# Filling TensorE between attention groups: equal shares for all pairs of a unit, or shares by the pair's place

## The edit

Within a stage the filling is no longer dealt out evenly among the pairs. Each pair has a weight: 5 for the first pair of a unit, 2 for its last, 3 for those between. The cut after pair n is at the share of the weights up to it. A unit of quarter 0 has two pairs (5, 2), of quarter 1 four (5, 3, 3, 2), of quarter 2 six and of quarter 3 eight. The order of the filling items, their number, and those in `head` and `tail` stay.

```diff
@@ -325,6 +325,10 @@
             self.step()
         rest, end = fill[head:len(fill) - tail], fill[len(fill) - tail:]
         pairs = len(gs) // 2
+        share = []
+        for n in range(pairs):
+            u, i = self.groups[gs[2 * n]]
+            share.append(5 if i == 0 else 2 if i == 4 * self.units[u][1] + 2 else 3)
         done = 0
         for n in range(pairs):
             a, b = gs[2 * n], gs[2 * n + 1]
@@ -347,7 +351,7 @@
             if i == 4 * g + 2:
                 self.q_free = max(self.q_free, u + 1 + Q_SLOTS)
             self.put("p", a)
-            upto = len(rest) * (n + 1) // pairs
+            upto = len(rest) * sum(share[:n + 1]) // sum(share)
             part = rest[done:upto]
             done = upto
             self.step()
```

## What the kernel has to compute

```python
x = L0_attn_data                                   # (4, 4096, 1024), float32
qkv = einsum('btc,oc->bto', x, qkv_w) + qkv_b      # q, k, v in 16 heads of 64
att = softmax(where(causal, einsum('bhqd,bhkd->bhqk', q, k) / 8, -inf))
out = einsum('bhqk,bhkd->bhqd', att, v)            # back to (4, 4096, 1024)
x = layernorm(x + einsum('btc,oc->bto', out, out_w) + out_b)
H = gelu((x @ U1) @ V1 + b1)                       # rank 256, width 4096
x = layernorm(x + (H @ U2) @ V2 + b2)
```

## Baseline

| | |
|---|---|
| time, median of 3 runs | 2384.59 us (2384.44 to 2389.74) |
| profiled execution | 2379.46 us, span of its slowest core 2377.9 us |
| spans of the 8 cores | 2362.9 to 2377.9 us |
| TensorE (PE) busy | 2299.3 us, 97% |
| VectorE (DVE) busy | 1564.6 us, 66% |
| ScalarE (ACT) busy | 1046.0 us, 44% |
| GpSimd (POOL) busy | 149.9 us, 6% |
| mean granted TensorE clock of the cores | 0.992 to 0.997 |
| HBM | 121 GB/s over the span |

### One profiled run, no edit

One profiled execution on the slowest core, in us unless ns is written; L12 is line 12 of the kernel. 1 busy time (PEld: TensorE's weight loads), 2 busy tenths in 40 slices (PEclk: granted clock), 3 DMA queues, 4 the chain that ended last, 5 costly groups with the idle time before them and its releaser, 6 DMA issues.

```text
span 2377.9 us, 40596 instructions; the slowest of 8 cores (2362.9 to 2377.9 us)
## 1 busy us (share of the span) xinstructions
PE 2299.3 (97%) x14568; PEld 991.2 (42%) x14568; DVE 1564.6 (66%) x1525; ACT 1046.0 (44%) x1302; POOL 149.9 (6%) x124
## 2 busy tenths in 40 slices
PE   7799999999999999999999999999999999999997
PEld 3344444444443444444444444434434444444443
DVE  5235587688788888655567677889879744354343
ACT  4234355455455555433444445555545533322221
POOL 0000000000000000000000000011112211120110
PEclk9999999999999999999999999999999999999999
DMA  7975473265335331242532423344333342120120
GB/s 214 231 238 164 135 257 117 93 228 150 123 125 179 102 117 59 82 167 77 207 114 73 172 90 116 99 147 129 105 92 84 85 139 83 54 71 31 41 71 36
DMA packets 187171, 291.12 MB, mean 122 GB/s; under 512 B 43488, under 2 KB 122464, under 8 KB 185440
## 3 DMA queue, kind: packets, MB, share of 16 engines
q1 hardware_dynamic: 186976, 288.53, 38.9%
HBM read 196.21 MB, written 92.27 MB: 121 GB/s over the span
## 4 chain that ended last, share of the span: by engine, by line
PE 86%; DMA 5%; issue 3%; ACT 2%; DVE 2%; POOL 1%; SPq 1%; ACTq 0%; DVEq 0%; POOLq 0%
PE S L953 14%; PE F L829 10%; PE F L830 9%; PE F L831 9%; PE O L979 8%; PE O L986 8%; PE O L829 6%; PE O L831 5%; PE O L830 5%; PE S L829 3%; PE S L831 3%; PE S L830 3%; DMA stg<-x_fullT 1%; ACT arB L1208 1%; DMA arA<-x_scr 1%
## 5 line engine op out<-in xcount | busy, mean ns | idle before, releaser
L1208 ACT ACTIVATE arB<-S,mneg 128x1024 f32<-128x1024 f32 (+6 forms) x640 | 583.3, 965 | 489.1 <-PE S L953 283.1
L829 PE MATMUL F<-arA 128*128 128x512 bf16 x1064 | 407.7, 383 | 22.8 <-DVE arA L1235 16.0
L953 PE MATMUL S<-arB 64*128 64x512 bf16 (+7 forms) x3840 | 408.4, 341 | 16.2 <-ACT arB L1208 14.9
L830 PE MATMUL F<-arA 128*128 128x512 bf16 x1064 | 406.4, 382 | 0.0
L831 PE MATMUL F<-arA 128*128 128x512 bf16 x1064 | 405.9, 382 | 0.0
L1334 DVE TENSOR_TENSOR wsum<-wsum,arB 128x2048 f32<-128x2048 f32 x144 | 332.6, 2310 | 4.4 <-DVE wsum L1334 0.3
L1348 DVE TENSOR_TENSOR arB<-arB 128x2048 bf16<-128x2048 f32 x96 | 222.4, 2317 | 113.4 <-ACT arB L1208 113.3
L953 PEld LDWEIGHTS S<-arB 64*128 64x128 bf16 x3840 | 148.6, 94 | 290.8 <-issue 189.4
L979 PE MATMUL O<-arB 128*64 128x512 f32 (+4 forms) x1280 | 239.8, 496 | 0.0
L1301 DVE TENSOR_TENSOR totl<-wsum 128x512 bf16<-128x512 f32 x128 | 98.2, 775 | 188.3 <-ACT wsum L1129 183.5
L829 PE MATMUL O<-arA 128*128 128x512 bf16 x536 | 204.1, 381 | 16.1 <-DVE arA L1235 10.2
(11 more groups left out here) (123 smaller groups left out, 2363.1 us busy)
## 6 DMA issues: line engine op xcount, KB each, us to landing
arB<-ks_scr SPq DMA_DIRECT2D x80, 512.0 KB, 4.5
arB<-vs_scr SPq DMA_DIRECT2D x80, 512.0 KB, 5.8
xs_scr<-arA SPq DMA_DIRECT2D x48, 512.0 KB, 12.0
arA<-xs_scr SPq DMA_DIRECT2D x12, 2048.0 KB, 8.8
ks_scr<-arA SPq DMA_DIRECT2D x64, 256.0 KB, 2.6
vs_scr<-arA SPq DMA_DIRECT2D x64, 256.0 KB, 3.0
stg<-x_fullT SPq DMA_DIRECT2D x28, 512.0 KB, 11.1
qs_scr<-arA SPq DMA_DIRECT2D x32, 256.0 KB, 9.8
```

What stands on the lines that cost most here:

```text
L829: e.matmul(out, lh, rh, start=start, stop=False)
L830: e.matmul(out, lh, rl, start=False, stop=False)
L953: last = e.matmul(self.S[par][:, h, q0:512], kt[hp, a], qt[hp, b, q0:512], start=(a + b == 0), stop=(a == 1 and d < 0))
L1208: e.activation(out=self.p32[G % P_SLOTS][:, par, :, q0:512], in_=self.S[par][:, :, q0:512], func=AF.Exp, bias=self.mneg[:, u:u + 1], scale ...
```

## Measured

About level: a run takes 0.21% more time than it did.

| | before | after |
|---|---|---|
| time, median of 22 runs | 2388.27 us | 2392.3 us |
| ratio of after to before | | 1.0021, 95% interval 1.0013 to 1.0029 |
| profiled execution, span of its slowest core | 2379.46 us, 2377.9 us | 2392.75 us, 2391.2 us |
| TensorE, VectorE, ScalarE busy on that core | 2299.3, 1564.6, 1046.0 us | 2306.8, 1560.1, 1044.7 us |
| mean granted TensorE clock of the cores | 0.992 to 0.997 | 0.991 to 0.994 |

The account below looks back on a forecast made before the run. TensorE was taken to bound the kernel, with instructions unchanged and only its waits moving: 2384.6 - 5 us of waits removed + 1.5 us lost gives about 2381 us, 8 times in 10 between 2372 and 2391 us.

Parts of the forecast that it names:

- win 5 us and cost 1.5: Over the whole kernel: 5 us of TensorE waits removed, 1.5 us lost at the last stage's start, giving about 2381 us.
- What bounds the kernel: In the 32 attention units TensorE bounds, busy 60.00 of 60 us in a stretch of the stage with the longest units.
- 4 to 6 us of waits removed: Mostly at the last attention stage's start: fuller first pairs let VectorE and ScalarE catch up, removing 4 to 6 us.
- its stock: All TensorE waits for exponentials, whole kernel: 14.9 us in 23 waits, about all to be won, doubled at best by unlisted gaps.
- a part of that piece's wait be won back: Last stage's start: of about 4 us waited by the fourth output piece, later waits return part, leaving 1 to 2 us lost.
- two thirds more: In a unit's first pair: two thirds more filling, so VectorE and ScalarE catch up before the next scores are asked for.
- The wait for the last weight split: Last stage's start: fourth output piece ready near 1568 us, split ends at 1571.03 + 1.23 us; about 4 us waited.
- The slower case that was named: Last stage's less-filled pairs: 0.3 us more at each of 32, plus 4 us, less 2; about 2396 us; chance slower 0.20.

## Review

### Why the prediction was wrong

**What the time did.** Moving filling to the first pair of each unit was to win 5 us and cost 1.5; it cost about 5 us (0.21%). The loss arises in the main in the last attention stage (5.9 us; the six others together lose 1.6 us), the one filled with output projection and normalization. With the new shares in that stage alone it took 328.5 us, with the new shares in all other stages alone 324.4 us, against 323.7 us before and 329.6 us with the full change. The cause of the slower time is therefore the new shares in that stage: there they took away 2.5 us of TensorE's waits for exponentials and brought 4.7 us of other waits (1.7 us for a late weight, 2.4 us in the last pair of the second unit, 0.6 us elsewhere), and 6.4 us more were spent at the lower clock, worth 3.2 us. With the shortest gaps that is 2.5 us more idle time and 3.2 us of clock, of the 5.9 us. Besides, the forecast started from a time of the kernel before that came out 3.7 us too low (2384.59 us over three runs, 2388.27 us over 22).

**What bounds the kernel: right.** TensorE stayed at 96% busy, and the six other attention stages that can be compared moved by 0.8 us each or less: three by +0.8, one by -0.8. In them the new shares found hardly a wait to remove. A part of the added time is one wait of 0.9 us, 0.2 us before, for the small operand of the softmax's bound, on core 3:

```profile
PE O L858 <- DVE rhs L1275: 0.9, 1, 0.9
```

**"4 to 6 us of waits removed": the step that failed.** The forecast took 14.9 us of waits for exponentials as its stock and let a third of it go, with the reason that a first pair with more filling lets VectorE and ScalarE catch up, and that most of the stock lies at the start of the last stage. It does not: on the core that it read, the first 50 us of the stage hold 7.3 of the 14.9 us. Of these the first wait, 2.3 us behind weight splits, is the same in all kernels, and the rest are the waits behind the fourth output piece, by which the forecast also let a part of that piece's wait be won back: they were counted twice. In the last stage the waits for exponentials near 48 us from its start did fall from 2.2 to 0.2 us as mean of the cores, and the 0.5 us ahead of them went: 2.5 us removed, half of what was forecast. But 2.4 us of new waits came in the last pair of the second unit. In this stage a unit's first pair has 6 or 7 items of filling instead of 4 or 5, and its last pair 3 instead of 4 or 5; the pairs between are nearly as before. (By the weights a first pair gets 60% more than an equal share, not two thirds more.) These are TensorE's waits in that stage on core 4, before:

```profile
PE S L953 <- ACT arB L1208: 4.8, 5, 2.3
PE O L829 <- ACT arA L1107: 2.3, 1, 2.3
PE O L869 <- DVE arA L1400: 1.2, 2, 0.6
```

and after the change:

```profile
PE S L957 <- ACT arB L1212: 6.1, 9, 2.3
...
PE F L834 <- ACT arA L1111: 2.4, 1, 2.4
...
PE O L873 <- DVE arA L1404: 1.2, 2, 0.6
PE O L990 <- DVE arB L1352: 1.1, 3, 0.4
PE O L990 <- DVE arB L1357: 0.6, 1, 0.6
```

What was missed is that the filling of this stage is a chain of its own: residual and statistics on VectorE, three GpSimd instructions, a normalization on ScalarE, transposes. The change moves each link against the groups of scores. The timeline of the new wait, core 4:

```profile
1705.44 0.67 POOL L1498 TENSOR_SCALAR mv<-mv 128x1 f32<-128x1 f32 x1 [0.18 <-POOL mv L1491]
...
1706.20 1.24 ACT L1100 ACTIVATE arA<-arA,mv 128x1024 f32<-128x1024 f32 x1 [4.02 <-POOL mv L1498]
...
1707.59 1.06 ACT L1106 ACTIVATE arB<-arA 128x1024 bf16<-128x1024 f32 x1
1708.55 2.04 ACT L1212 ACTIVATE arB<-S,mneg 128x512 f32<-128x512 f32 x4
1709.37 0.34 PE L957 MATMUL S<-arB 64*128 64x128 bf16 x6 [1.75 <-ACT arB L1212]
```

ScalarE has the exponentials of scores that TensorE finished by 1704.4 us, but its list puts a normalization first, and for that it waits 4.02 us for GpSimd. Two instructions later the exponentials start, and TensorE has waited 1.75 us for a scores bank. In the kernel before the same normalization held ScalarE for only 1.73 us, and TensorE did not wait. Over the stage ScalarE's waits for GpSimd grew from 13.1 to 28.3 us on this core. With ScalarE's first ten normalizations of the stage put three steps later in its order they fell to 5.5 us, the stage from 329.6 to 324.8 us, and the kernel to 0.9988 of the time before (0.9977 to 1.0).

This is a cause of the new waits, but not what sets the two ways of sharing apart. The same edit with equal shares also shortened the stage, from 323.7 to 319.8 us, and the kernel took 2376.07 us against 2381.31 us with the new shares. When the hold is nearly gone from both, the new shares still lose 5 us, by the weight split (1.9 us), by waits for row sums and low parts (1.9 us more than with equal shares), and by the clock (1.9 us), less 0.5 us of waits for exponentials.

**The wait for the last weight split: right.** The forecast was 4 us of wait at the start of the last stage and 1 to 2 us lost. The fourth output piece waited 3.8 us on the core that the forecast had read, 0 to 3.8 us by core and 1.7 us as mean, since it had moved ahead of one group pair while the split comes with a DMA that did not move. With these pieces put back a pair, this wait was gone, and waits of 1.3 us as mean for exponentials and low parts stood in the first 46 us, instead of its 1.7 us and 0.4 us for low parts.

**The clock: not in the sum, and its largest single term.** The time at 1.2 GHz in this stage rose from 3.4 to 9.8 us per core, from 8 to 23 stretches on 8 cores, counted by their 3.4 us. The waits beside or behind which they stand took 1.75 to 3.8 us after the change. There is then one on all 8 cores at the wait near 284 us, one on 5 of 8 at the new wait near 157 us, and in the first 20 us of the stage 10 where there were 3; the four that stood near 48 us before are gone with the waits there. Only a part of the added stretches thus belongs to added waits: 4 to the wait for the last weight split and 5 to the new one near 157 us. Three more stand behind the first wait of the stage, 2.3 us in both kernels, where the number varies from run to run: with the new shares in all earlier stages and equal shares here, 5 of 8 cores had one. Seven more stand at a wait of 2.3 us that only changed its place. Core 4 in two windows, the first behind the wait near 284 us, the second at full clock:

```profile
1835.50:1838.90 3.40, 3.40 (x15) 0.84 (x13) 2.91 (x2) 0.17 (x1) 3.22 (x3) 0.51 0.02 5
1842.00:1845.40 3.40, 3.05 (x20) 1.11 (x20) 2.11 (x1) 3.31 (x4) 0.00 (x0) 1.00 0.98 189
```

and the same twelve scores matmuls ahead of the wait and behind it:

```profile
1830.44 1.47 PE L957 MATMUL S<-arB 64*128 64x512 bf16 x12
...
1836.42 2.72 PE L957 MATMUL S<-arB 64*128 64x512 bf16 x12
```

They take 2.72 us at a granted clock of 0.51 and 1.47 us at 1.00. A stretch of 3.4 us thus loses about 1.7 us, where the wait ahead of it took 2.4 us. The Trainium skill, page "TensorE: Matmul & The Clock Gate", section "What's actually happening", has the clock set by how busy TensorE has been recently, at 1.2 or 2.4 GHz; the low stretches behind the waits agree with it.

**What stays open.** The wait for the copied transposed rows is 2.3 us in both kernels, and the change only put it at another tile. Before, at 149 to 152 us, one of 8 cores had a low stretch with it, and with equal shares and the later normalizations 4 of 8; after, at 282 to 287 us, all 8 had. Why one place draws the low clock more often than the other was not settled. Nor was it tried which of the two altered weights, the 5 or the 2, costs more.

**The slower case that was named.** It had middle and last pairs short of filling with VectorE nearly full, and 2396 us. It had scores that wait 0.3 us more for exponentials at each of the 32 pairs, 9.6 us in all. Scores did wait more, but at two places: 1.8 us in the last pair of the second unit, by the held ScalarE, and 0.1 us near 210 us. Values that wait for VectorE's low parts came beside them, 0.4 us near the start and 0.6 us in the second unit. The direction was right; of the 9.6 us, 2.9 us are in the listed waits, and the clock that made up more than half of the loss was not in it either.

### What to carry to other kernels

Where one engine is 97% busy, the stock of a reordering is not all its waits but those whose releaser really gets ahead; ask of each item that moves what the in-order engines have queued behind it. Filling that is itself a chain over several engines has to be checked link by link, and a link that waits for a slow engine belongs behind the work that feeds the bottleneck: moving ScalarE's normalizations three steps later won 0.34% with equal shares, more than any sharing of the filling did here. Count a wait on TensorE with the clock behind it: in this stage 2.5 us more of waits came with 3.2 us of lower clock, a good part of it at a wait that only changed its place.

### What the hardware showed that was not expected

The middle one of GpSimd's three instructions on a single column took from 0.57 to 2.40 us in the last stage of the changed kernel on core 4. Two of them there:

```profile
1831.82 2.17 POOL L1488 TENSOR_SCALAR mv<-mv 128x1 f32<-128x1 f32 x1 [21.37 <-DVE mv L1312]
1834.14 2.40 POOL L1491 TENSOR_TENSOR mv<-mv,pc 128x1 f32<-128x1 f32 x1
```

while VectorE ran

```profile
1831.62 2.29 DVE L1352 TENSOR_TENSOR arB<-arB 128x2048 bf16<-128x2048 f32 x1
1833.83 4.68 DVE L1338 TENSOR_TENSOR wsum<-wsum,arB 128x2048 f32<-128x2048 f32 x2
```

Each of the two is about as long as a VectorE instruction of 2.3 us beside it, whose two operands both come from SBUF. The Trainium skill, page "SBUF — State Buffer", section "🔬 SBUF: two separate sides", has GpSimd and such a VectorE instruction share one pair of ports, held by one of them for its whole instruction. The traces agree with that rule. Over the whole span and all 8 cores, those of the chain's one-column instructions beside which no VectorE instruction took both operands from SBUF (366 after the change, 370 before) took 0.21 to 0.57 us, and those beside which one did (274 and 270) took 0.57 to 2.79 us. No run here took VectorE's work away to show it by experiment. It would explain why a chain of three one-column instructions holds ScalarE for 4 us when VectorE is nearly full.
